# Layers 1 and 2 of a four-layer graph network, written out step by step in place of hardware loops

**Profile.** How to read it: one execution, slowest core, us unless ns; L and a number is a source line. 1 busy time by engine, 2 the same in 40 slices (tenths; PEclk the granted TensorE clock), 3 DMA queues, 4 the chain that set the end, 5 groups by cost and what they waited for, 6 DMA issues and landing times. The chain is left out here.

```text
span 1706.5 us, 32127 instructions
## 1 busy us (share of the span) xinstructions
PE 1460.6 (86%) x9657; PEld 1247.2 (73%) x9721; DVE 1196.0 (70%) x2322; ACT 959.0 (56%) x2535; POOL 5.4 (0%) x24
## 2 busy tenths in 40 slices
PE   3664788989899898998989975999999999998564
PEld 3553556868787677877868774899999999997554
DVE  4886677677777777677777644566666666666788
ACT  2564786656556565565655312566666666665554
POOL 0000000000000000000000000000000000000000
PEclk9997899999999999999999997999999999999877
DMA  2220567868668676776767655867667667671122
GB/s 69 75 62 14 214 253 283 302 237 289 246 259 300 225 275 244 275 295 227 276 245 277 253 183 195 315 236 254 252 235 256 247 238 255 245 248 46 56 75 68
DMA packets 137523, 366.82 MB, mean 215 GB/s; under 512 B 12896, under 2 KB 71904, under 8 KB 137440
## 3 DMA queue, kind: packets, MB, share of 16 engines
q1 hardware_dynamic: 137040, 365.81, 59.7%
q10 hardware_dynamic: 400, 0.00, 0.0%
HBM read 231.54 MB, written 134.22 MB: 214 GB/s over the span
## 5 line engine op out<-in xcount | busy, mean ns | idle before, releaser
L863 DVE TENSOR_TENSOR b_wt<-bank,b_aT 128x512 f32<-128x512 f32 (+1 forms) x192 | 109.5, 599 | 142.3 <-PE bank L703 140.2
L1153 DVE TENSOR_REDUCE c_var<-c_ysq 128x4 f32<-128x512 f32 (+1 forms) x192 | 114.1, 594 | 117.0 <-ACT c_ysq L1101 95.7
L661 PE MATMUL wide<-b_vv,put_w 128*128 128x512 f32 (+1 forms) x384 | 171.8, 529 | 24.5 <-DVE b_vv L838 22.6
L1043 PE MATMUL wide<-W2c,c_h 128*128 128x128 f32 x1280 | 174.4, 275 | 4.5 <-issue 0.2
L838 DVE TENSOR_TENSOR b_vv<-bank,b_vv 128x512 f32<-128x512 f32 (+1 forms) x192 | 114.3, 599 | 86.9 <-ACT b_vv L759 83.7
L1043 PEld LDWEIGHTS wide<-W2c,c_h 128*128 128x128 f32 x1280 | 170.0, 193 | 4.3
L687 PE MATMUL bank<-b_wt,b_SITl 128*128 128x136 f32 x1280 | 162.8, 283 | 7.4 <-DVE b_wt L863 7.4
L687 PEld LDWEIGHTS bank<-b_wt,b_SITl 128*128 128x128 f32 x1280 | 158.7, 192 | 14.0 <-DVE b_wt L863 9.4
L703 PE MATMUL bank<-b_grl,b_SJl 128*128 128x128 f32 x1280 | 154.6, 276 | 5.1 <-ACT b_os L786 3.4
L1073 PEld LDWEIGHTS bank<-c_z,c_SIT 128*128 128x128 f32 x1280 | 153.9, 193 | 5.5 <-DVE c_z L1161 2.3
L1073 PE MATMUL bank<-c_z,c_SIT 128*128 128x128 f32 x1280 | 154.5, 276 | 2.1 <-DVE c_z L1161 2.1
(11 more groups left out here) (213 smaller groups left out, 2949.8 us busy)
## 6 DMA issues: line engine op xcount, KB each, us to landing
si_d<-b_SI SPq DMA_DIRECT2D x64, 640.0 KB, 3.0
sj_d<-b_SJ SPq DMA_DIRECT2D x64, 640.0 KB, 4.0
sit_d<-b_SIT SPq DMA_DIRECT2D x64, 640.0 KB, 5.0
b_SJl<-sj_d SPq DMA_DIRECT2D x64, 640.0 KB, 5.3
b_SITl<-sit_d SPq DMA_DIRECT2D x64, 640.0 KB, 5.7
c_SJ<-sj_d SPq DMA_DIRECT2D x64, 640.0 KB, 4.0
c_SI<-si_d SPq DMA_DIRECT2D x64, 640.0 KB, 5.2
c_SIT<-sit_d SPq DMA_DIRECT2D x64, 640.0 KB, 4.2
```

The costliest lines, as they stand in the source:

```text
L661: pe.matmul(out, e.put_w[:, pos, :], vv[:, (pos + k) % 2, 0:width(k)], start=(pos == 0), stop=False)
L863: v.tensor_tensor(wt[:, mb, 4 * k:4 * k + rr, 0:P].rearrange("p r (h f) -> p r h f", h=HEADS), ring[k][:, 0:P * rr].rearrange("p (r h f) - ...
L1043: d = pe.matmul(bY[k][:, a:a + P], h[:, k, a:a + P], e.W2c[:, :], start=False, stop=(j == last))
L1153: v.tensor_reduce(var[:, k, 0:r], ysq[:, k, 0:width(k)].rearrange("p (j f) -> p j f", f=P), AX.X, ALU.add).then_inc(sum_ok, 1)
```

**Timings so far.**

| | before |
|---|---|
| median of 3 runs | 1713.37 us (1710.48 to 1713.9) |
| the profiled execution's own time | 1708.26 us |
| its span in the profile | 1706.5 us |
| TensorE matmul busy | 1460.6 us (86%) |
| VectorE busy | 1196.0 us (70%) |
| ScalarE busy | 959.0 us (56%) |
| mean busy share of the DMA queue for data (q1) | 59.7% |
| layer 1, 400 to 500 us: TensorE busy | 92.32 us of 100 |
| layer 2, 1200 to 1300 us: TensorE busy | 99.01 us of 100 |

**Reference program.**

```python
# layer 1
g_l = (h @ W_l.T).reshape(b, n, H, F)
g_r = (h @ W_r.T).reshape(b, n, H, F)
g_sum = g_r[:, :, None, :, :] + g_l[:, None, :, :, :]
e = jnp.einsum('bijhf,f->bijh', jax.nn.leaky_relu(g_sum, SLOPE), w_attn)
a = jax.nn.softmax(jnp.where(mask == 0, -jnp.inf, e * mask), axis=2)
out = jax.nn.leaky_relu(jnp.einsum('bijh,bjhf->bihf', a, g_r).reshape(b, n, H * F), SLOPE)
...
# layer 2
h = jax.nn.relu(hi[:, :, None, :] + hj[:, None, :, :] + b1)   # hi, hj: x times the halves of W1
y = _layernorm(jnp.einsum('bijk,kl->bijl', h, W2) + b2, gamma, beta)
out = jnp.einsum('bij,bijh->bih', adj, y)
...
x = _layernorm(x + layer(x, adj, ...), axis=-1)
```

**Modification.** The helper that drives the steps no longer opens a loop. It calls every step with Python integers, from graph -1 (the step that only fills the pipeline) to the last, so that each engine's stream holds all the steps one after another and every wait is on a constant. The steps themselves are untouched.

```diff
-def every_step(eng, step, extra, first=1):
-
-
-    step(0, -1, False)
-    for n in range(8 * first):
-        step(n // 8, n % 8, False)
-    with eng.Fori(first, B // 8 - 1) as K:
-        for pos in range(8):
-            step(K, pos, True)
-    for n in range(B - 8, B + extra):
+def every_step(eng, step, extra, early=1):
+
+
+    for n in range(-early, B + extra):
         step(n // 8, n % 8, False)
...
-                every_step(sp, step, 13, 2)
+                every_step(sp, step, 13)
...
-                every_step(pe, step, LAG + 3, 2)
+                every_step(pe, step, LAG + 3)
...
-                every_step(act, step, LAG + 3, 2)
+                every_step(act, step, LAG + 3)
...
-                every_step(v, step, LAG + 3, 2)
+                every_step(v, step, LAG + 3)
```

**Forecast.** TensorE was taken to bound the kernel, so only the loop's own cost could go: about 1.5 us in layer 2, 1.4 plus 0.4 in layer 1, about 3.3 us, from 1713.4 to 1710 us, range 1705 to 1716.

**Effect.** About level: a run takes 0.42% less time than it did.

| | before | after |
|---|---|---|
| median | 1711.44 us (1710.48 to 1713.9, 10 runs) | 1704.38 us (1700.29 to 1708.54, 10 runs) |
| profiled execution, and its span | 1708.26, 1706.5 us | 1707.98, 1706.3 us |

The ratio after to before is 0.9958, with a 95% interval from 0.9946 to 0.9970: 7.1 us less, between 5.1 and 9.2 us. The forecast of 1710 us lies above every execution of the changed kernel, and the measured median is 0.6 us under the range of 1705 to 1716.

What follows compares the result with a forecast made beforehand.

Steps and rivals of the forecast that it cites:

- Layer 2's turns: Layer 2's loop: each of five turns between passes costs 0.31 us on TensorE's path, about 1.5 us in all.
- Layer 1: Layer 1's loop: 0.28 us a pass, 1.4 us over five passes, plus 0.4 us for four turns.
- Code loading: Newly straight graphs, both layers: fetching at 0.1 us each gives about 1717 us, or 1720 without the gain; slower: chance 0.15.

**Why the prediction was too cautious.**

The main cause of the measured 7.1 us, about half of them, is that the loop made TensorE's own stream slower in every step of layer 1, not only at its turns (the jumps from one pass of eight graphs to the next). Ahead of the first gather of a graph the loop computes a semaphore target in a register, and that shows as 0.05 to 0.08 us in most graphs; with the turn and with a step that has more such waits it comes to 0.80 us a pass. This was measured with the softmax stalls, in which TensorE waits for VectorE, filled by matmuls that add zero, so that the clock stayed at 2.4 GHz through the passes: 102.80 us a pass with loops, 102.00 us written out, 3.9 us over five passes. Writing out TensorE's stream alone gave the whole of it (101.93 us a pass), and writing out all the other streams gave none (102.83 us). Without the filling the gap ahead of these first gathers is the same: 7.5 us over the forty graphs in the kernel before, 4.6 us in the changed one. Whether it is the arithmetic itself or the wait on a register was not tried.

Point by point:

- **Layer 2's turns, forecast at 0.31 us each and 1.5 us in all: right.** In the changed kernel four graphs take 31.73 us almost throughout, where those with a turn had taken 32.03 us, and layer 2 without its last four graphs shrank by 1.25 us, from 445.79 to 444.54. That the turn lies on the path was right too, but not on TensorE's: it stayed when TensorE alone was written out and went when all the others were. ScalarE's rectifier opens each graph of layer 2, 7.93 us after that of the graph before. At a turn ScalarE waits for nothing that the profile shows ("issue"), and in the kernel before 8.23 us pass:

```profile
1179.62 0.67 ACT L1094 ACTIVATE c_h<-bank,b1c 128x512 f32<-128x512 f32 x1
...
1187.85 1.26 ACT L1094 ACTIVATE c_h<-bank,b1c 128x512 f32<-128x512 f32 x2 [0.20 <-issue]
```

With all streams but TensorE's written out and the stalls of layer 1 filled, the same two stand 7.93 us apart:

```profile
1170.59 1.47 ACT L1110 ACTIVATE c_h<-bank,b1c 128x512 f32<-128x512 f32 x2
...
1178.52 1.47 ACT L1110 ACTIVATE c_h<-bank,b1c 128x512 f32<-128x512 f32 x2
```

- **Layer 1, forecast at 0.28 us a pass and up to 0.1 us a turn, 1.8 us in all: the step that failed.** The 0.28 us were read between the stall of the second graph of a group and that of the sixth, four steps, and were then taken for a pass of eight graphs. A saving that comes with every step has to be scaled to all the steps. The stretch also ended at a wait that is longer without the loop (0.47 us against 0.38), so that part of the saving was waited away inside it. In the filled kernels the pass costs 0.80 us, 0.22 of them in the step with most waits ahead of a gather. The turn was priced rightly: its step is shortened by 0.16 us, some 0.1 us more than the others. With filling the term is 3.9 us. Without filling the five passes took 526.90 and 529.59 us with loops and 524.56 and 524.61 us written out: 2.3 to 5.0 us less by the pair, the mean 3.7.
- **A term that the sum did not have.** The last twenty matmuls of layer 2, behind a wait of 2.1 us, ran partly at 1.2 GHz with the loops (3.64 us) and at 2.4 GHz written out (2.50 us). The stretch of the last four graphs of layer 2 took 27.4 to 27.8 us in the four traces in which the other engines loop there, and 26.2 us in the four in which they do not: 1.1 to 1.6 us. Why the clock falls in the one and not in the other is open.
- **The base.** The forecast subtracted from 1713.4 us, the median of three runs; ten runs gave 1711.4. With the same 3.3 us it would have said 1708.1, still 3.8 us too high. That the change is faster at all, to which the forecast gave 0.42, does not rest on luck: the two costs that it named were both there.
- **Code loading, the way to a slower kernel: it did not come.** The queue for instructions fetched 1.31 MB in place of 0.67 (80 packets, not 41), and the stages with newly straight code took 3.6 us less, not more. What the two longer stages ahead of and between them, 2.5 us each, owe to it was not tested. In layer 2 written out, two intervals of four graphs are 31.85 and 31.89 us long, 0.3 us too much in all; they appear in every trace with ScalarE, VectorE and SyncE written out there, and not with TensorE alone written out. Their cause was not tested. The Trainium skill, Runtime: NRT & Kernel Launch, section "Instruction fetch mechanics", says that an engine fetches its next page of code by itself while it runs the current one, that a taken branch can force a fetch before execution goes on, and that this is one reason to unroll. The traces agree as far as they go: the stages with newly straight code got shorter, and layer 2's turn cost 0.31 us; no row tells whether a turn waits for a fetch.

The sum with filling is 3.9 + 1.3 + 1.5 = 6.7 us (513.84 to 509.97, 445.85 to 444.52, 27.80 to 26.25), of 7.9 us between the medians. Without filling the same terms of the two profiled executions, before and after, give 2.3 + 1.25 + 1.2 = 4.8 us, of a measured 7.1 with an interval from 5.1 to 9.2. The rest is not assigned, and what the two executions lost in stages that are straight in both kernels (2.5 us twice) is not in these sums. An explanation of the 7.1 us by fewer stretches at the lower clock behind the softmax stalls falls: with the stalls filled these stretches are gone from the five passes in both forms, and the difference there remained. Nor do the runs without filling differ much in their clock: the mean granted share is 0.948 over 23 runs of the kernel before and 0.949 over the ten of the changed one, and at 0.948 alone three runs of the one took 1711.49 to 1712.26 us and three of the other 1703.89 to 1705.85.

**What to carry to other kernels.**

Compare a loop with its written-out head or tail step by step over a whole pass, not over a convenient part of it, and look at the instruction ahead of the first matmul of each step: a cost of 0.07 us is too small for a list of waits, but forty graphs of it are about 3 us. Ask of each engine's stream by itself what its loop costs; here TensorE's stream alone carried the gain in the passes of layer 1, and the other streams that in layer 2. And do not take one profiled execution for the kernel: here the spans of the two were 0.2 us apart and the medians 7.1 us.

**What the runs showed of the hardware.**

Filling the softmax stalls with matmuls that add nothing made the kernel faster by 12.5 us with loops (1699.36 against 1711.84 us; 0.9940, interval 0.9924 to 0.9956), and by about as much written out (0.9888 against 0.9958 of the kernel before). Each fall of the clock to 1.2 GHz behind such a stall had cost 1.5 to 1.7 us: in the kernel before, the pass with one such stretch took 104.17 us and those with two 105.63 to 105.75 us; in the changed one it was 103.60 and 105.22 to 105.28 us. The idle time in these stalls is thus paid twice, once as a wait and once as slow matmuls behind it.

Executions of one and the same kernel differ in time as they do in the clock that they are granted. Of 23 runs of the kernel before, the six with a mean granted clock of 0.950 or more took 1707.9 to 1709.4 us, and those at 0.946 or 0.947 took 1712.5 to 1714.2 us.
